# Order of the slab loads and of the last convolution's quarters in a four-layer graph network

## The diff under test

Slab 0 alone is issued ahead of the level-1 row stores; slab 1 goes in front of the store of row tile 4 and slab 2 in front of that of row tile 7. Slabs 3 and 4 are issued after the level-1 features have been stored and gathered, slabs 6 and 7 after those of level 2. The last convolution runs its eight row tiles for one column quarter after another, waits for each PSUM bank and each half of its operand where it is first needed, and is preceded by three filler products in place of five.

```diff
                     sp.wait_ge(sem("two_out"), 32)
-                    for n in range(3):
-                        slab_in(n)
+                    slab_in(0)
                 for rt in range(TL[l]):
+                    if l == 1 and rt in (4, 7):
+                        slab_in(1 if rt == 4 else 2)
                     for q in range(QL[l]):
                         bk.wait_read(sp, f"nat{l}_{rt}_{q}")
...
             pay_out(0)
             rows_out(1)
+            pay_out(1)
+            sp.wait_ge(*at("xs_in", 1, 16 * TL[2]))
             slab_in(3)
-            pay_out(1)
             slab_in(4)
             rows_out(2)
             slab_in(5)
+            pay_out(2)
+            sp.wait_ge(*at("xs_in", 2, 16 * TL[3]))
             slab_in(6)
-            pay_out(2)
             slab_in(7)
...
-                idle_product("conv6", 0, 5)
-                for q in range(1, 4):
-                    bk.wait_free(pe, "conv6", q)
-                for q in range(2):
-                    bk.wait_read(pe, "y6", q)
+                idle_product("conv6", 0, 3)
...
-                for r in range(6):
-                    for q in range(4):
-                        step(r, q)
                 for q in range(4):
-                    for r in (6, 7):
+                    bk.wait_free(pe, "conv6", q)
+                    for r in range(8):
+                        if q == 0 and r % 4 == 0:
+                            bk.wait_read(pe, "y6", r // 4)
                         step(r, q)
```

## What the kernel has to compute

```python
h = relu(layernorm(x)); x = x + (adj.T @ h) / adj.sum(0)[:, None]      # x (2048,128), adj (2048,2048)
h = relu(layernorm(x)); x = x + sage(h, adj, W, b)
h = relu(layernorm(x)); x = x + unet(h, adj, conv_w, conv_b, pool_w, bn_g, bn_b)
h = relu(layernorm(x)); x = x + concat([h, adj @ h]) @ weight

def unet(x, adj, ...):                       # N = 2048 -> 1024 -> 512 -> 256 and back
    x = bn(relu(gcn(x, adj)))
    for i in (1, 2, 3):
        A2 = (A + I) @ (A + I) * (1 - I)     # augment
        perm = top_k(tanh(x @ p / norm(p)), n // 2)
        x, A = x[perm] * vals, A2[perm][:, perm]
        x = bn(relu(gcn(x, A)))
    for j in (2, 1, 0):
        x = res[j] + zeros.at[perm[j]].set(x)
        x = bn(gcn(x, A[j]))                 # relu too, but for j = 0
    return x
```

## The kernel as it stood

| | |
|---|---|
| median of 3 runs | 740.65 us (738.33 to 741.41) |
| profiled execution, own time | 740.75 us |
| its span | 739.0 us |
| busy: PE, DVE, ACT, POOL | 94%, 35%, 29%, 23% |
| granted TensorE clock | 0.9 or more in 39 of 40 slices; 0.7 in the slice from 499 to 517 us |
| moved by DMA in that slice | 370 GB/s (mean over the span 189 GB/s) |
| chain that ended last | PE 72%, DVE 10%, DMA 7%, ACT 7%, issue 2% |
| 16 DMA issues of 2 MB `big<-adjT_part`, median issue to landing | 15.0 us |

### Its profile

The page is one execution under the profiler, slowest core; times in us unless marked ns, Lnnn a source line. Parts: engine busy times, 40 slices in busy tenths (PEclk is TensorE's granted clock), DMA queues, the critical chain, the costliest instruction groups (busy, mean ns, idle before and its releaser), DMA issues.

```text
span 739.0 us, 9880 instructions
## 1 busy us (share of the span) xinstructions
PE 695.4 (94%) x3579; PEld 375.6 (51%) x3579; DVE 256.8 (35%) x689; ACT 215.4 (29%) x424; POOL 168.5 (23%) x156
## 2 busy tenths in 40 slices
PE   8999999999998999899999999987998889998998
PEld 4556554465544655444444446544554544444445
DVE  4766776043359633100000001160214135226601
ACT  3876633121117833101000002343023232112301
POOL 2999900000004417121100000013200370000000
PEclk9999999999999999999999997999999999999999
DMA  9556189999300862597445027829415595096601
GB/s 315 191 214 218 67 323 404 354 338 309 94 0 2 309 272 75 126 240 174 96 120 126 29 30 236 304 112 370 145 43 172 193 352 216 23 409 246 241 0 58
DMA packets 83910, 139.38 MB, mean 189 GB/s; under 512 B 37928, under 2 KB 63424, under 8 KB 80288
## 3 DMA queue, kind: packets, MB, share of 16 engines
q1 hardware_dynamic: 75936, 107.53, 43.8%
q0 software_dynamic: 7936, 31.34, 11.7%
HBM read 101.34 MB, written 48.00 MB: 202 GB/s over the span
## 4 chain that ended last, share of the span: by engine, by line
PE 72%; DVE 10%; DMA 7%; ACT 7%; issue 2%; POOL 1%; SPq 0%; DVEq 0%; ACTq 0%; POOLq 0%
PE ps L1872 22%; PE ps L1566 14%; PE ps L1523 7%; PE ps L1755 4%; PE ps L1951 4%; PE ps L1456 4%; PE ps L1519 3%; PE ps L1686 2%; PE ps L1704 2%; DMA a_rows<-big 2%; PE ps L1552 2%; ACT mid L921 1%; PE ps L1463 1%; DMA big<-adj_unit,perm 1%; DMA features<-big 1%
## 5 line engine op out<-in xcount | busy, mean ns | idle before, releaser
L1872 PE MATMUL ps<-big 128*128 (+1 forms) x768 | 166.7, 379 | 4.5 <-DVE big L1358 2.5
L1566 PE MATMUL ps<-big,mid 128*128 128x512 f16 (+1 forms) x576 | 127.1, 379 | 2.1 <-DVE mid L1082 1.7
L1872 PEld LDWEIGHTS ps<-big 128*128 (+1 forms) x768 | 74.9, 98 | 94.2 <-issue 5.0
L779 ACT ACTIVATE mid<-ps 128x512 f32<-128x512 f32 (+2 forms) x49 | 27.7, 590 | 236.7 <-PE ps L1872 139.5
L1566 PEld LDWEIGHTS ps<-big,mid 128*128 128x128 f16 (+1 forms) x576 | 56.0, 98 | 68.7 <-issue 4.6
L1099 DVE SCALAR_TENSOR_TENSOR big<-ps,big 128x512 f16<-128x512 f32 x64 | 41.9, 686 | 22.8 <-ACT big L815 22.4
L1463 PE MATMUL ps<-ident,ones 128*128 128x512 f16 x183 | 45.9, 393 | 3.5 <-POOL plus_s L632 2.5
L1523 PE MATMUL ps<-mid 128*128 128x512 f32 x96 | 49.1, 594 | 0.0
L1481 PE MATMUL ps<-big 128*128 128x512 f16 x192 | 47.6, 393 | 0.0
L662 POOL TENSOR_TENSOR mid<-mid 128x2048 f32<-128x2048 f32 x10 | 45.3, 4526 | 0.0
L1755 PE MATMUL ps<-mid,big 128*128 128x512 f32 (+1 forms) x84 | 41.8, 601 | 2.2 <-ACT big L888 1.4
(11 more groups left out here) (217 smaller groups left out, 804.6 us busy)
## 6 DMA issues: line engine op xcount, KB each, us to landing
big<-adjT_part SPq DMA_DIRECT2D x16, 2048.0 KB, 15.0
adjT_part<-big SPq DMA_DIRECT2D x8, 2048.0 KB, 21.8
mid<-in_adj SPq DMA_DIRECT2D x12, 1024.0 KB, 5.0
res<-in_adj SPq DMA_DIRECT2D x4, 1024.0 KB, 4.9
a1T_rows<-mid SPq DMA_DIRECT2D x8, 512.0 KB, 2.7
a_rows<-big SPq DMA_DIRECT2D x8, 512.0 KB, 2.7
x_nat<-in_x SPq DMA_DIRECT2D x4, 256.0 KB, 7.8
features<-mid SPq DMA_DIRECT2D x1, 1024.0 KB, 26.4
```

The lines of the kernel that those rows point to most:

```text
L779: bk.read(nc.scalar.activation(dst, src, ACT.Copy, **kw), stage, i)
L1566: ins = T.matmul(ps[:, q, :], xx[:, k, :], atp[j][:, k, q * 512:(q + 1) * 512], start=start and n == 0, stop=stop and n == len(pairs) - 1, ...
L1872: ins = T.matmul(ps[:, bk.bank(f"sel0_{c}_{half}"), :], sel_b[c % 3][jb][:, k, :], sel_l[jl][:, k, half * 512:(half + 1) * 512], start=sta ...
```

## On the chip

Change in run time: -0.97%.

The changed kernel takes 733.01 us (median of 4 runs, 731.38 to 733.99), the kernel before in the same comparison 740.33 us: the ratio is 0.9903, 95% interval 0.9879 to 0.9927, a gain of 7.3 us (5.4 to 9.0 by the interval) where 12.7 were forecast.

The account below looks back on a forecast made before the run. The prediction held that the start of each dependent step counts, since much of TensorE's 94% busy time is filler; 1.3 + 5 + 4 - 1 + 2.6 + 0.8 = 12.7 us takes 740.65 to 728.0 us, range 722.5 to 735.

Parts of the forecast that it names:

- First pooled convolution: Level-1 convolution: with only one slab ahead of the row stores, TensorE's idle of 1.32 us goes, a gain of 1.3 us.
- First selection: Level-1 gathers: landing sooner and a clock that dips less, minus a delayed last row store, net gain 5 us.
- quieter gathers: First selection: gathers without slabs 3 and 4 beside them take an estimated 4 us each, 6 us less.
- slab 2 before the last store: First selection: slab 2 goes out just before the last row store and costs that store an estimated 2.5 us.
- a clock that dips less: First selection: TensorE's clock, read as down to 0.7 during the gathers' wait, should dip less, gaining 1.5 us.
- Second selection: Level 2: feature store ahead of slab 6 takes about 3 us, not 8.18, gaining 4 of the 5 us.
- a late slab 6: After the two-tile convolution: slab 6, issued late, is wanted soon, giving 1 us back.
- Last convolution: One quarter of VectorE work left behind the product gains 2.6 us; shorter filler and later operand wait, 0.8 us.
- The way to end slower: Slab 2 delays last store and first gathers about 6 us, slabs 6 and 7 hold products 10 more: 745 us.

## Afterwards

### Why the prediction was right in direction and too high

The outcome in one sentence: the change gains 7.3 us (733.01 against 740.33, ratio 0.9903) and not 12.7, because slab 2 (one of eight 2 MB loads that feed the filler) was put in front of the last 512 KB row store, on which the first gather of the first selection waits. That store took 9.31 us instead of 3.07, the first gather followed the permutation product by 7.94 us instead of 1.70, and with slab 2 moved two stores earlier and nothing else changed the kernel took 726.33 us, a gain of 14.1 us (against 740.44 beside it) and more than the 12.7 forecast.

- **First pooled convolution, forecast 1.3 us.** The mechanism was right, the size too small. It was read as TensorE's idle of 1.32 us in one trace. Three more traces of kernels with the three slabs still in front showed 2.33, 3.77 and 4.08 us of idle and half clock behind it; over four such traces the stage, from the start of its product to the permutation product, took 42.65 to 46.13 us, mean 44.5, and over three with the loads split 39.14 to 41.26, mean 39.9. The trace read had its clock at 0.50 just ahead of the stores (456 to 460 us), so TensorE ran out of work later, at 474.7 us in place of 472.4. By these averages the part is worth about 4.6 us, an estimate from seven single executions. The trace of the whole change had the same low clock at that place, and against the trace read it gained 1.4 us; that the forecast of 1.3 fits this pair is luck.
- **First selection, forecast 5 us net: the step that failed.** It was made of 6 us for quieter gathers, 2.5 us lost to slab 2 before the last store, and 1.5 us from a clock that dips less. The first and the third together, 7.5 us, nearly hold where nothing else is changed: with slabs 3 and 4 alone moved, the stretch from permutation product to first product fell from 22.93 to 16.64 us, 6.3 us, its clock stayed at 1.00, and the kernel took 735.02 us (ratio 0.9928). How the 6.3 us divide between gathers and clock isn't shown. The second was sized at 2.5 us and is 6.2 (9.31 against 3.07). The slab was issued 1.3 us before the store and was still being waited for 9.5 us after its issue; taking the store's delay to be less than half a slab had no row behind it, and the 8.18 us of the feature store behind a slab, already in the rows, would have given 5. The third rested on a misread slice (the clock of 0.7 on the page stood for 443 to 462 us, not for the gathers' wait, where it was 0.76 from 505 to 512 us), and in the whole change it got the wrong sign by the late store and slab: TensorE used up its filler, waited 2.25 us for slab 2 and 3.03 for the gather, and the granted clock was 0.50 from 505 to 512 us. Net the stage lost 1.3 us against the trace of before; with slab 2 two stores earlier it gained 6.0 (16.91 us).
- The Trainium skill, page "DMA: Bandwidth & Descriptors", section "Queues, rings and completion order", says that within one queue "On each SDMA engine descriptors are consumed in ring order". The traces agree: a 512 KB store behind a 2 MB load landed after 9.31 and 9.57 us, without it after 3.07.
- **Second selection, forecast 4 us less 1 for a late slab 6.** The mechanism was right, the size a little too large. The feature store took 2.9 us in place of 8.2, and the way from permutation to the two-tile convolution 16.44 in place of 18.78 us; this part alone gave 0.29% (0.09 to 0.49), 2 us. Slab 6, feared to come late, was never waited for. Slab 7 was, in two of the three traces that have this part, for 1.62 and 0.33 us. The kernel with only the last convolution changed also had 16.98 us there, its feature store taking 4.9 us, so the 2 us are an average and not a constant.
- **Last convolution, forecast 2.6 us behind the product and 0.8 ahead of it.** The mechanism was right: with this part alone changed the kernel took 736.91 us against 741.31, and the stretch from the operand to the last layer fell from 38.99 to 35.55 us, with the product itself at 20.88 us in both. The sum of 3.4 us was met because two errors cancelled: 2.2 us came behind the product and 1.2 ahead. VectorE's 2.1 us for each quarter no longer pile up: it ended 2.3 us after the product, before 4.7.
- **The way to end slower** (slab 2 delays store and gathers by 6 us, late slabs 6 and 7 cost 10 more) was right in its first half: the store took 6.2 us longer, and with the order of slabs 0 to 2 alone changed the kernel took 743.22 us against 740.44, a loss. In the whole change slabs 3 and 4 no longer ran beside the gathers behind that store, and the stretch from permutation to first product took 24.20 us in place of 29.63; this and the two last parts made it a gain. The second half did not come.

What stays open: how often the clock dips ahead of the row stores or in level 2, and why. It was at 0.50 from 456 to 460 us in the traces of before and of the whole change, and at 1.00 there in the five others, three of which issue their slabs in the order of before and two in that of the whole change. So the order of the slabs alone isn't the cause.

### What to carry to other kernels

A big load and a small store on one queue are one line: before a load is moved, list what is issued behind it, and who waits for that. A filler load belongs where the next store has slack, here two stores earlier, and not in front of the last store before a gather. Where a wait hangs on how two streams of work happen to meet, as TensorE and the stores did here, one trace is one draw (1.32 us, and 2.33 to 4.08 in three others): read the wait in several before it is put in a sum. Where an engine's work per part is longer than the interval at which the parts finish at the end, finish the parts one after another over the whole product.

### What the runs showed of the hardware that was not expected

- Filler that itself waited for a load did not keep the clock up. In the whole change it waited 2.25 us for its slab, to 503.39 us, and the granted clock fell to 1.2 GHz (0.50) behind that wait, before the 3.03 us wait for the gather had begun:

```profile
502.00:504.00 2.00, 0.61 (x3) 0.32 (x4) 0.00 (x0) 0.00 (x0) 0.00 (x0) 1.00 1.05 400
504.00:506.00 2.00, 2.00 (x8) 0.72 (x6) 0.00 (x0) 0.00 (x0) 0.74 (x1) 0.67 0.77 233
506.00:508.00 2.00, 0.58 (x2) 0.00 (x0) 0.00 (x0) 0.00 (x0) 1.39 (x3) 0.50 0.45 88
```

  It stayed there to about 515 us, and eight transposes behind the gather took 1.97 us in place of 1.04. In the kernel before, a wait of 2.58 us for the gather was followed by 0.50 from 508 to 511 us too. In the two runs where the gathers came in time (the longest wait for one 1.13 and 1.05 us), the clock stayed at 2.4 GHz (1.00) through the selection. The Trainium skill, page "TensorE: Matmul & The Clock Gate", section "Part 1: The HAM clock gate", says that the gate is set by how busy the engine has been recently; the traces agree.
- Unchanged code had its own spread: the stretch from the start of level 2 to its permutation product took 22.0 to 24.2 us over the seven traces, 24.23 in one with the clock at 0.50 from 571 to 577 us.
- A 2 MB slab issued beside the 16 gathers of kept rows, which another queue carries, took 22.1 to 28.8 us to land in the seven traces, against medians of 12.3 to 15.6 us over all 16 such loads.
